# Row maxima carried by DMA, one-SBUF-input vector operations, narrow output-projection tiles and a written-out image loop in a convolution, attention and mixture-of-experts kernel

## What was changed

1. **Row maxima.** `negate`, the PE transposes and the copy are gone. DVE's block maximum goes to `row_max`; SP writes it to DRAM element by element, waits, and reads it back as a row of `qs`. The row in `ks` is -1 in place of 1. The first score tile of a chunk waits for the rows that it needs.
2. **Vector operations.** Divide keeps its product in PSUM (`xb`) in place of the SBUF tile `onorm`, so that the last step has one SBUF input; the bank is released by that last step. The small operations of the group norm take in-place or PSUM operands. ACT normalizes `xin` in place and copies it into `pad`; POOL's multiply-add goes and a one-column memset comes.
3. **Narrow tiles.** Project and denominators use four column groups of 32 in place of two of 64. Values use weights of 128 rows with zeros in the other half, so that they have the form of the visit's tiles, and are placed directly behind a visit (`beside_visit`).
4. **Image loop.** The 35 slots are written out, with constants in place of registers. SP walks the same list: `fetch`, `row` and `store`; t2 and x2 are stored together once xn2 is ready.
5. **Due times** have new values.

```diff
-SUM_LAG, APPLY_LAG = 1.01, 3.11
-GATHER_AFTER, DIVIDE_AFTER, DIVIDE_STEP = 0.43, 0.1, 1.21
-STATS_AT, STATS_STEP, PAD_AT, PAD_STEP = 92.84, 2.24, 117.72, 14.17
+SUM_LAG, APPLY_LAG = 1.22, 3.72
+GATHER_AFTER, DIVIDE_AFTER, DIVIDE_STEP = -0.19, 0.1, 0.73
+STATS_AT, STATS_STEP, PAD_AT, PAD_STEP = 93.6, 2.18, 117.81, 17.71
...
-NORMS_AT = (68.5, 74.2, 77.6, 81.7, 93.2, 95.7, 101.0, 106.2)
+NORMS_AT = (69.7, 74.5, 77.8, 81.9, 92.7, 95.9, 101.3, 106.5)
...
-VALUES_AT = (55.0, 57.5)
-BORDER, LAST_MAX = 57.95, 9.34
-ROW_AFTER = (0.6, 9.5, 13.9)
+VALUES_AT = (50.8, 58.0)
+BORDER, LAST_MAX = 58.0, 9.34
+ROW_AFTER = (1.2, 4.1)
+FETCH_AT, STORE_AT = 60.89, 113.0
...
+def beside_visit(at):
+    edge = (VALUE_AFTER + VISIT_AT) % VISIT
+    return -int((edge - at) // VISIT) * VISIT + edge + 0.03
...
-ACT_LAG = 0.74
+ACT_LAG = 0.9
...
-    with engine.Fori(0, loops) as t:
-        x_total[0] = x_first
-        for j in range(2):
-            slot(Image(j + 3, t), Image(j + 2, t), Image(j + 1, t), Image(j, t), t)
...
+    stage_of = [Image(n) for n in range(images)]
+    for n in range(images + 3):
+        slot(*(stage_of[n - k] if 0 <= n - k < images else None for k in range(4)))
...
+                    elif kind == "row":
+                        r, = a
+                        blocks = slice(r * MR, min((r + 1) * MR, KB))
+                        n0, n1 = blocks.start * P, min(blocks.stop * P, S)
+                        sp.wait_ge(rowmax_ready, im.count(NMR, r + 1))
+                        sp.dma_start(row_dram[par, blocks, :].rearrange("b p -> p b"), row_max[:, par, blocks].bitcast(F32),
+                                     allow_slow_non_contiguous=True).then_inc(row_bounced, 16)
+                        sp.wait_ge(row_bounced, im.count(16 * NMR, 16 * r + 16))
+                        sp.dma_start(qs[par][KS:KS + 1, n0:n1].bitcast(F32), row_dram[par:par + 1].rearrange("a b p -> a (b p)")[:, n0:n1]).then_inc(row_ready[r], 16)
+                    elif kind == "store":
+                        sp.wait_ge(xn2_ready, im.count(CH, CH))
+                        sp.dma_start(t2_dram[n].rearrange("a c n -> (a c) n"), t2[:, par, :]).then_inc(t2_stored[par], 16)
+                        sp.dma_start(x2_dram[n].rearrange("a c n -> (a c) n"), xn2[:]).then_inc(x2_stored, 16)
...
-                        gp.tensor_scalar(xin[:, cols], xin[:, cols], gs[:, 0:1], gb[:, 0:1], ALU.mult, ALU.add).then_inc(pool_chain, 1)
+                        gp.memset(turned_to[:], 0.0).then_inc(pool_chain, 1)
...
-                        v.tensor_scalar(neg_max[:, KS + blocks.start:KS + blocks.stop], block_max[:, blocks], -1.0, None, ALU.mult).then_inc(negmax_ready, 1)
-                    elif kind == "row":
...
-                        v.tensor_copy(qs[par][KS:KS + 1, n0:n1], m_bank[place.bank()][KS:KS + 1, 0:n1 - n0]).then_inc(m_used, 1)
+                        v.tensor_reduce(row_max[:, par, blocks], part_max[:, blocks, :], AX.X, ALU.max).then_inc(rowmax_ready, 1)
...
-                            v.tensor_tensor(onorm[:], xb[:, 0:QW], rden[:], ALU.mult).then_inc(x_used, 1)
+                            v.tensor_tensor(xb[:, QW:2 * QW], xb[:, 0:QW], rden[:], ALU.mult).then_inc(divided, 1)
...
-                            v.scalar_tensor_tensor(t2[:, par, cols], onorm[:], bo_col[:, 0:1], base[:, par, cols], ALU.add, ALU.add).then_inc(t2_ready, 1)
+                            v.scalar_tensor_tensor(t2[:, par, cols], xb[:, QW:2 * QW], bo_col[:, 0:1], base[:, par, cols], ALU.add, ALU.add).then_inc(x_used, 1)
...
-                            s.activation(pad[:, rows, 1:1 + HW], xin[:, cols].rearrange("c (h w) -> c h w", w=HW), ACT.Identity,
-                                         bias=gb[:, 0:1], scale=gs[:, 0:1]).then_inc(pad_hi, 1)
+                            s.activation(xin[:, cols], xin[:, cols], ACT.Identity, bias=gb[:], scale=gs[:]).then_inc(x_normed, 1)
+                            act.wait_ge(x_normed, im.count(CH, r + 1))
+                            s.activation(pad[:, rows, 1:1 + HW], xin[:, cols].rearrange("c (h w) -> c h w", w=HW), ACT.Copy).then_inc(pad_hi, 1)
...
-                            wait(pe, m_used, place.m(place.after))
+                            for r in range(rows_needed(c - 1), rows_needed(c)):
+                                pe.wait_ge(row_ready[r], im.count(16, 16))
...
-                            for h in range(2):
-                                last = mm(xb[h * C:(h + 1) * C, n * QW:(n + 1) * QW], weights[:], osb[:, c % 2, h * QW:(h + 1) * QW], start=True, stop=True)
+                            for j in range(4):
+                                h, cols = j // 2, slice(j % 2 * U, (j % 2 + 1) * U)
+                                last = mm(xb[j * U:(j + 1) * U, n * QW:(n + 1) * QW], weights[:, cols], osb[:, c % 2, h * QW:(h + 1) * QW], start=True, stop=True)
...
-                            last = mm(xb[j * U:(j + 1) * U, to:to + size * U], wv_st[rows, :], moving, start=True, stop=True)
+                            last = mm(xb[j * U:(j + 1) * U, to:to + size * U], wv_st[:, n, :], moving, start=True, stop=True)
```

More of the change, by code:

```diff
@@ L135, in timeline @@
             order += [(at + PROJ_AT + PROJ_STEP * (n // 2) + 0.01 * (n % 2), "prepare", "proj", (q, n)) for n in range(4)]
-    order += [(VALUES_AT[n] + lag, "prepare", "values", (n,)) for n in range(2)]
+    order += [(beside_visit(VALUES_AT[n]) + lag, "prepare", "values", (n,)) for n in range(2)]
+    order += [(FETCH_AT, "normalize", "fetch", ()), (STORE_AT, "norms", "store", ())]
     ahead = AHEAD * MR
@@ L145, in timeline @@
             if b % MR == MR - 1 or b == KB - 1:
-                for n, kind in enumerate(("blockmax", "negate", "row")):
+                for n, kind in enumerate(("blockmax", "row")):
                     order.append((place + ROW_AFTER[n], stage, kind, (b // MR,)))
@@ L216, in walk, with slot @@
     x_total = [0]
-    def slot(normalize, prepare, attend, norms, t=None):
+    def slot(normalize, prepare, attend, norms):
         stages = {"normalize": normalize, "prepare": prepare, "attend": attend, "norms": norms}
@@ L224, in slot @@
                     x_uses[stage, kind, args] = len(x_uses)
-                if kind in ("proj", "max", "row"):
+                if kind in ("proj", "max"):
                     uses[kind, args] = len(uses)
@@ L363, in _ @@
                         load(wk_st[rows, r, :], w_k)
-                    load(wv_st[rows, :], w_v)
                     load(bo_col[rows, :], b_o.rearrange("(c a) -> c a", a=1))
                 sp.wait_ge(fills_done, 1)
+                for h in range(2):
+                    load(wv_st[h * C:(h + 1) * C, h, :], w_v)
                 for j in range(GROUP):
                     load(wo_st[j * U:(j + 1) * U, :], w_o)
[L370 to L377, removed]
-                    for h in range(2):
[L379 to L404, removed]
+                def step(stage, kind, im, place, *a):
+                    n, par = im.c, im.parity
+                    if kind == "fetch":
+                        if n:
+                            sp.wait_ge(pad_hi, im.count(CH, 0))
+                            sp.wait_ge(pad_lo, im.count(CH, 0))
+                            sp.wait_ge(xn_ready, im.count(CH, 0))
+                        src = x_flat[n]
+                        for h in range(2):
+                            sp.dma_start(xin[h * C:(h + 1) * C, :], src).then_inc(x_loaded, 16)
+                        for h in range(2):
+                            sp.dma_start(xpk[h * C:(h + 1) * C, :].rearrange("c (r w) -> c r w", w=HW), x_rows[n, h]).then_inc(xpk_loaded, 16)
+                    elif kind == "row":
[11 more added lines that the diff above has]
+                        sp.dma_start(x2_dram[n].rearrange("a c n -> (a c) n"), xn2[:]).then_inc(x2_stored, 16)
@@ L406, in _ @@
+                walk(sp, images, 0.0, step)
                 for j in range(2):
@@ L691, in step @@
                         mm(m_bank[place.bank()][:, 0:MW], qs[par][0:KS, b * P:(b + 1) * P], ks[par][0:KS, m * MW:(m + 1) * MW], start=True, stop=True).then_inc(m_done, 1)
-                    elif kind == "row":
-                        r, = a
-                        pe.wait_ge(negmax_ready, im.count(2 * NMR, 2 * r + 2))
-                        wait(pe, m_used, place.m(place.use + 1 - MB))
-                        for b in range(r * MR, min((r + 1) * MR, KB)):
-                            last = mm(m_bank[place.bank()][0:KS + 1, b % MR * P:(b % MR + 1) * P], neg_max[:, b:b + KS + 1], ident_r[:], start=True, stop=True)
-                        last.then_inc(m_done, 1)
                     elif kind == "score":
@@ L773, in step @@
                         if n == 0:
-                            wait_apart(pe, xn_ready, im.count(CH, CH), values_passed)
-                        wait_apart(pe, x_used, place.x(place.x_use), values_passed)
-                        rows = slice(n * C, (n + 1) * C)
```

(2 more changed lines are left out.)

131 lines of the change are left out of this document (48 added, 83 removed).

## What the kernel has to compute

```
x = x + conv3x3(group_norm(x, 32 groups), sign(weight))
t = tokens(x)                                # 32 images x 3136 tokens x 64
n = layer_norm(t)
Q, K, V = n @ W_q, n @ W_k, n @ W_v          # 32 columns each
w = softmax(Q @ K.T / sqrt(32))              # 3136 x 3136 for each image
t = t + (w @ V) @ W_o + b_o + n
t = t + experts(layer_norm(t))               # 8 experts, softmax gate by position
```

## The kernel as it stood

| what | value |
|---|---|
| median of 3 runs | 7569.28 us (7566.72 to 7577.81) |
| profiled execution | 7563.37 us, its span 7561.7 us |
| PE busy | 7229.4 us (96% of the span) |
| DVE busy | 5437.3 us (72%) |
| ACT busy | 4267.5 us (56%) |
| POOL busy | 5608.5 us (74%) |

### Its profile

How to read it: one execution, slowest core, us unless ns; L and a number is a source line. 1 busy time by engine, 2 the same in 40 slices (tenths; PEclk the granted TensorE clock), 3 DMA queues, 4 the chain that set the end, 5 groups by cost and what they waited for, 6 DMA issues and landing times. The chain is left out here.

```text
span 7561.7 us, 162050 instructions
## 1 busy us (share of the span) xinstructions
PE 7229.4 (96%) x47378; PEld 3642.1 (48%) x47378; DVE 5437.3 (72%) x9566; ACT 4267.5 (56%) x9201; POOL 5608.5 (74%) x5524
## 2 busy tenths in 40 slices
PE   6999999999999999999999999999999987999999
PEld 4555555555555555555555555555555532333332
DVE  6787878787778787787877787878788723444444
ACT  1565656555555555555555555555556553555555
POOL 2888888888888888888888888888888881222222
PEclk7999999999999999999999999999999987999999
DMA  1011101011111111001011111101100002333333
GB/s 29 14 23 23 23 23 23 23 23 23 23 23 23 23 23 23 23 23 23 23 23 23 23 23 23 23 23 23 23 23 22 10 14 62 85 78 84 84 83 79
DMA packets 218262, 242.59 MB, mean 32 GB/s; under 512 B 147128, under 2 KB 200760, under 8 KB 213376
## 3 DMA queue, kind: packets, MB, share of 16 engines
q1 hardware_dynamic: 205184, 207.34, 11.5%
q0 software_dynamic: 12288, 25.71, 1.6%
HBM read 155.89 MB, written 77.07 MB: 31 GB/s over the span
## 5 line engine op out<-in xcount | busy, mean ns | idle before, releaser
L650 ACT ACTIVATE probs<-bank 128x392 f32<-128x392 f32 x6400 | 2809.1, 497 | 2022.2 <-PE bank L704 2001.0
L504 DVE TENSOR_REDUCE part_max<-bank 128x1 f32<-128x448 f32 x5600 | 3218.6, 612 | 629.8 <-PE bank L691 614.1
L446 POOL TENSOR_TENSOR psum<-probs 128x392 f32<-128x392 f32 x2048 | 2098.4, 1025 | 496.2 <-ACT probs L650 475.3
L691 PE MATMUL bank<-ks,qs 96*128 96x448 f32 x5600 | 2390.2, 431 | 78.2 <-DVE part_max L504 71.8
L449 POOL TENSOR_TENSOR psum<-psum,probs 128x392 f32<-128x392 f32 x2048 | 2099.9, 1025 | 267.8 <-ACT probs L650 101.6
L704 PE MATMUL bank<-qs,ks 97*128 97x392 f32 x6400 | 2040.5, 369 | 69.1 <-issue 47.1
L713 PE MATMUL bank<-probs,vs 128*32 128x392 f32 x12288 | 1775.8, 509 | 21.9 <-POOL psum L449 12.4
L715 PE MATMUL bank<-psum,ones 128*32 128x392 f32 x4096 | 1748.3, 509 | 0.0
L691 PEld LDWEIGHTS bank<-ks,qs 96*128 96x128 f32 x5600 | 1065.8, 190 | 1380.0 <-DVE part_max L504 819.6
L704 PEld LDWEIGHTS bank<-qs,ks 97*128 97x128 f32 x6400 | 1188.7, 190 | 468.9 <-ACT probs L650 249.7
L1055 DVE SCALAR_TENSOR_TENSOR h<-ebank,tmp_n,gate_w 128x784 f32<-128x784 f32 x512 | 529.3, 1034 | 645.6 <-PE ebank L1108 645.6
(11 more groups left out here) (133 smaller groups left out, 5787.3 us busy)
## 6 DMA issues: line engine op xcount, KB each, us to landing
xin<-in_x_dram SPq DMA_DIRECT2D x64, 784.0 KB, 8.5
xs<-x_dram SPq DMA_DIRECT2D x512, 98.0 KB, 2.4
xpk<-in_x_dram SPq DMA_DIRECT2D x64, 392.0 KB, 11.9
t_dram<-t SPq DMA_DIRECT2D x32, 784.0 KB, 11.7
x_dram<-xn SPq DMA_DIRECT2D x32, 784.0 KB, 3.6
res<-t_dram SPq DMA_DIRECT2D x256, 98.0 KB, 2.5
out_dram<-fin POOLq DMA_DIRECT2D x256, 98.0 KB, 2.5
w1f<-in_L_ffn_W_dram SPq DMA_DIRECT2D x2, 128.0 KB
```

The source lines that it names most:

```text
L446: gp.tensor_tensor(into, one, two, ALU.add).then_inc(sum_part, 1)
L504: v.tensor_reduce(part_max[:, b, m:m + 1], m_bank[place.bank()][:, 0:MW], AX.X, ALU.max).then_inc(m_used, 1)
L650: s.activation(probs[:, held(c, k), :], s_bank[n % 3][:, 0:2 * QW], ACT.Exp, scale=SCALE).then_inc(p_ready, 1)
L691: mm(m_bank[place.bank()][:, 0:MW], qs[par][0:KS, b * P:(b + 1) * P], ks[par][0:KS, m * MW:(m + 1) * MW], start=True, stop=True).then_inc( ...
```

## Measured

Faster: a run takes 4.4% less time than it did.

The changed kernel takes 7242.65 us (median of four runs, 7240.38 to 7246.97) against 7573.55 before: 0.9564 of it (95% interval 0.9548 to 0.9581; intervals stand in brackets from here on), 331 us less.

The account below looks back on a forecast made before the run. PE's own list was taken to set a slot, POOL nearest behind. Terms -78 - 103 - 72 - 25 - 10 + 10 + 4 = -274 from 7563.4 gave 7289; 5.9 for the median of the runs made it 7295 us, range 7180 to 7430.

Parts of the forecast that it names:

- Forecast -78: Image loop: written out, its 26 slots take what the already written-out slot takes, 78 us less.
- Forecast -103 with 78 as the lower end: Row maxima: PE loses its transposes (78 us) and the first score tile's wait for the row copy (25 us).
- the 25 us: First score tile of a slot: its 0.8 us wait for the last row's copy goes, in 31 slots.
- I take the visible 72 whole: Vector operations: with 426 us less on DVE, PE's whole visible wait for DVE's maxima goes, -72 us.
- priced at +10: Pad: ACT's one pass becomes two, mostly covered by ACT's idle time and the tiles PE may run ahead, +10 us.
- it has 25 us idle in a slot: Pad, on POOL: 133 us of multiply-adds lost cancel against longer waits for ACT; with idle time left, no effect.
- the sum: All terms for the whole kernel added up, -274 us, giving a forecast of 7295 us.
- the rival of the gain given back: Shorter slots leave POOL less slack and savings become waits; only loop and row maxima pay: 7402 us, chance 0.18.
- Forecast -25 and -10: Narrow tiles: project loses a change of form of 0.1 us each, -25 us; values lose about three a slot, -10.
- The rival by which narrow weight loads do not hide: Eight more weight loads of 0.108 us per project cost 214 us in place of -25: 7534 us, chance 0.03.
- The 8 us: Row maxima's DMA round trip through DRAM: taken as 8 us, between bounds of 4 and 24.
- Either lies inside 98, so it costs nothing: Row round trip: 8 or 24 us stays hidden before score tiles need the row, up to 98 us.

Follow-up runs that it names:

- e5_rows: The changed kernel with row maxima made as before, negation and copy on DVE and transposes on PE, in place of the DMAs: 7306.32 us, 0.9651.
- e4_onorm: The changed kernel with the divide's product in an SBUF tile again, so the last divide step has two SBUF inputs: 7322.16 us, 0.9668.
- e1_loop: The kernel before with nothing changed but its image loop written out: 7490.95 us, 0.9887.
- e2_due: The changed kernel with the old due times of what both kernels have: 7323.09 us, 0.9666.
- e12_pad_due: The changed kernel with the pad as before (one ACT pass, multiply-add on POOL) and also the old due times: 7428.89 us, 0.9812.
- e6_pad: The changed kernel with the pad made as before, one ACT pass and the multiply-add on POOL: 7423.77 us, 0.9809.

## Looking back

### Why the prediction was right, and where it was not

**Loop: right.** Forecast -78, measured -84, and the slots are those of the one that was already written out. That a taken branch breaks the prefetch of instructions is in the Trainium skill ("Runtime: NRT & Kernel Launch", Instruction fetch mechanics); the gaps of up to 3.9 us agree, but that instruction loading makes them was not shown here.

**Row maxima: right sign, too large.** Forecast -103 with 78 as the lower end; undoing them costs 64, which the intervals do not tell from 78 but do from 103. By the due times of the changed kernel the first score tiles do not wait for a copy (e5_rows), so the 25 us belong to where the last copy stood, not to the transposes.

**Vector operations: only sized roughly.** "I take the visible 72 whole" was meant for 426 us less on DVE. PE's visible wait fell by 22 only. What counts is where DVE's time stands: 214 us of it cost 18 us of waits for the maxima in e5_rows, 109 us of it 53 in e4_onorm, at the 105 places where PE already waited. Why the product in PSUM gains nothing in e1_loop stays open.

Why the step was long, the traces show. The Trainium skill ("SBUF — State Buffer", Who interferes with whom) says that a DVE operation with two SBUF inputs contends with a GpSimd operation that reads SBUF, and one with a single SBUF input does not. The trace agrees. Two of the 256 last steps of the kernel before, the first beside an operation of POOL and the second with POOL idle:

```profile
5813.48 1.03 POOL L446 TENSOR_TENSOR psum<-probs 128x392 f32<-128x392 f32 x1
5813.64 1.08 DVE L591 SCALAR_TENSOR_TENSOR t<-onorm,bo_col,base 128x196 f32<-128x196 f32 x1
...
6225.78 0.42 DVE L591 SCALAR_TENSOR_TENSOR t<-onorm,bo_col,base 128x196 f32<-128x196 f32 x1
```

The first ends 0.21 us behind POOL's operation. Of the 256, 254 start while POOL works and end 0.22 us (median) behind its operation; the two that start with POOL idle take 0.41 and 0.42 us. In e4_onorm 32 start with POOL idle and take 423 ns. In the changed kernel, with one SBUF input, 196 start while POOL works and take the same 422 ns as the other 60. So the 877 ns were no duration of the step: more than half was a wait for POOL.

**Pad: the step that failed.** ACT's second pass was priced at +10, and PE's waits for ACT rose by 9.5 us. That holds only with the new due times: by the old ones these waits are 67.0 us with two passes (e2_due) and 25.3 with one (e12_pad_due). And "it has 25 us idle in a slot" and "Nothing" for POOL's 133 us of multiply-adds were read from the mean of a slot. POOL's idle time lies in the first half. The trace of before has it too; in it the second half of the slot behind the loop:

```profile
5786.60:5877.40 90.80, 87.14 (x573) 47.61 (x573) 81.69 (x155) 55.56 (x125) 84.59 (x81) 1.00 0.03 10
```

Here 81 instructions of POOL take 84.6 of 90.8 us, and the timeline gives a wait ahead of two of them only, 0.64 and 0.43 us. The four multiply-adds, 4.2 us a slot, stand in this stretch, so POOL limits half a slot at nearly the same length as PE's list limits the whole. In e1_loop both limits are near: a slot is 187.5 us, and POOL has no wait in its last 90. Taking the pad from POOL there leaves PE's list and adds waits for ACT (7 us in all), and e6_pad, with everything but the pad, stops at POOL's 186.0 us a slot, 67 us below e1_loop. Together the two give 248. That fits the old due times, which cost 80 us alone and 5 beside the old pad, and the seven prices (84 for the loop made alone, and 80, 47, 80, 64, 181, 13 for undoing), which add up to 549 and not 331. The 52 us of excess over the sum can't be put to one part; without POOL's relief the change ends at 7424 (e6_pad), which is the rival of the gain given back (7402), for the reason it named: less slack on POOL. The sum adds up PE's list alone. It came near because the change lifts POOL's limit too, by an edit that the sum prices at nothing; to that extent the hit is luck.

**Due times: a term left out.** Nothing was put down for them, and they hold 80 us. PE's waits for ACT are 54 of these; which of the numbers does it was not tried.

**Narrow tiles: right, undersized.** Forecast -25 and -10, measured 47 and 13. The change of form is 0.12 us rather than 0.1, 30 of the 47 over 248 projects, and project itself is 0.03 us shorter, another 7; the remaining 10 are within the intervals, and so are the 13. The rival by which narrow weight loads do not hide (+214) is out: with twice the loads project takes 0.78 us in place of 0.81. The rule of the Trainium skill weighed there ("TensorE: Matmul & The Clock Gate", Part 3, The mechanism), by which weight loads overlap running matmuls only where the row group differs, does not hold for these tiles either: they share the row group, and project's rounds of eight records follow in 0.33 us.

**Round trip: hidden, but the margin was wrong.** The 8 us were a guess for write and read together; SP waits 1759.3/220 = 8.0 us for the write alone, and the read comes on top. "Either lies inside 98, so it costs nothing" asked when a score tile would be late. The first to be late is the fetch behind rows 5 and 6, 8 us more a row cost 115 us there, and 18 units of due time take them away.

### What to carry to other kernels

Before pricing relief on a second engine at nothing, cut the slot where that engine's idle time ends and read it there: an engine at 87% of a slot was at its limit for half of it. Where two limits lie within a few microseconds, a part's worth depends on what else is done, so an edit that gains next to nothing alone may be what lets the others pay. Before taking an operation's mean duration as its price, look at what another engine does beside it: the divide's 877 ns held a wait. For a queue that blocks on each round trip, the margin is that of whatever stands next in it, not of the data it brings.

### What the hardware showed that was not expected

One-column operations on DVE shortened by even more than the wide one, and for the same reason. The group's variance reads its mean square from PSUM now and takes 157 ns, against 839 with both inputs in SBUF; a neighbour with all its inputs still in SBUF stays at 818. Of the 32 before, 28 start beside an operation of POOL and take 0.94 us in the mean, 4 with POOL idle 0.16. Groups by line, the first from before and the others after:

```profile
L540 DVE TENSOR_TENSOR gvar<-gm,gsq 128x1 f32<-128x1 f32 x32 | 26.9, 839 | 1.1
...
L494 DVE SCALAR_TENSOR_TENSOR mv<-mv 128x1 f32<-128x1 f32 x32 | 26.2, 818 | 1.1
...
L502 DVE TENSOR_TENSOR gvar<-bank,gsq 128x1 f32<-128x1 f32 x32 | 5.0, 157 | 1.1
```

SP waits 8.0 us in the mean, and up to 10.3, until a DMA of 2 KB written element by element has landed, and all that stands behind it in SP's list waits as well. And ACT's plain copy of 784 columns takes 863 ns where the pass with scale and bias takes 1037.
